# SyncE's order of issue in an attention batch: maxima first, loads for later batches last

## What was changed

In each call of attend, SyncE now issues for b_ = 0: the maxima out, Q of pair n+1, the maxima in, K of pair n+1; then the loads of qb and kr for pair n+2, of x, of the rows to scatter, and the store of the sums; and then the same four for b_ = 1. Before, qb, kr, x and the rows stood ahead of everything, and Q and K ahead of the maxima.

```diff
-            def load_main_operands(n, b_):
+            def load_queries(n, b_):
                 for term, part in enumerate((Q_HI, Q_HI, Q_LO)):
...
+
+            def load_keys(n, b_):
                 for term, part in enumerate((K_HI, K_LO, K_HI)):
...
             def attend(n, u, h):
                 w = 1 - u
-                if within(n, 0, PAIRS - 2):
-                    hold(sp, qbd_done, 8 * (n + 1), seen_sp)
-                    hold(sp, mx_ps, 16 * (n + 1), seen_sp)
-                    load_max_operands(n + 2, u)
-                if within(n, 0, PAIRS):
-                    need(sp, sum_stored[u], 16 * h)
-                    sp.dma_start(x_res[u], pair_of(x_v, n)).then_inc(xres_in[u], 16)
-                for pair, v, hp in sent_beside(n, u, h):
-                    if isinstance(n, int) and pair == 0:
-                        sp.wait_ge(routed, 1)
-                    need(sp, scattered[v], 128 * hp)
-                    sp.dma_start(stage[v], xd[:, bass.ds(pair * TP, TP), :]).then_inc(stage_in[v], 16)
                 for b_ in range(2):
-                    if within(n, 0, PAIRS - 1):
-                        need(sp, s_ps, 3 * (STEPS * n + 2 * b_ + 2))
-                        load_main_operands(n + 1, b_)
                     if within(n, -1, PAIRS - 1):
                         sp.wait_ge(mt_done, 2 * (n + 1) + b_ + 1)
                         sp.dma_start(m_dram[w, b_], mxt[:, b_, :]).then_inc(m_out[b_], 16)
+                    if within(n, 0, PAIRS - 1):
+                        need(sp, s_ps, 3 * (STEPS * n + 2 * b_ + 2))
+                        load_queries(n + 1, b_)
+                    if within(n, -1, PAIRS - 1):
                         sp.wait_ge(m_out[b_], 16 * (n + 2))
                         rows = m_dram[w, b_].rearrange("(r s g i) q -> s r (g i q)", r=2, s=2, g=G)
                         dst = qm[b_][PR_ROWS:PR_ROWS + 2].rearrange("s (r g) t -> s r (g t)", r=2)
                         sp.dma_start(dst, rows).then_inc(m_in[b_], 16)
-                    if b_ == 0 and within(n, 1, PAIRS + 1):
-                        sp.wait_ge(res_done, 2 * n)
-                        sp.dma_start(pair_of(acc_v, n - 1), x_res[w]).then_inc(sum_stored[w], 16)
+                    if within(n, 0, PAIRS - 1):
+                        load_keys(n + 1, b_)
+                    if b_ == 0:
+                        if within(n, 0, PAIRS - 2):
+                            hold(sp, qbd_done, 8 * (n + 1), seen_sp)
+                            hold(sp, mx_ps, 16 * (n + 1), seen_sp)
+                            load_max_operands(n + 2, u)
+                        if within(n, 0, PAIRS):
+                            need(sp, sum_stored[u], 16 * h)
+                            sp.dma_start(x_res[u], pair_of(x_v, n)).then_inc(xres_in[u], 16)
...
+                        if within(n, 1, PAIRS + 1):
+                            sp.wait_ge(res_done, 2 * n)
+                            sp.dma_start(pair_of(acc_v, n - 1), x_res[w]).then_inc(sum_stored[w], 16)
```

More of the change, by code:

```diff
@@ L409, in _ @@
             for b_ in range(2):
-                load_main_operands(0, b_)
+                load_queries(0, b_)
+                load_keys(0, b_)
             norm(18, 0, 9)
@@ L439, in attend @@
                         sp.dma_start(dst, rows).then_inc(m_in[b_], 16)
-                    if b_ == 0 and within(n, 1, PAIRS + 1):
-                        sp.wait_ge(res_done, 2 * n)
-                        sp.dma_start(pair_of(acc_v, n - 1), x_res[w]).then_inc(sum_stored[w], 16)
+                    if within(n, 0, PAIRS - 1):
[8 more added lines that the diff above has]
+                            sp.dma_start(x_res[u], pair_of(x_v, n)).then_inc(xres_in[u], 16)
+                        for pair, v, hp in sent_beside(n, u, h):
+                            if isinstance(n, int) and pair == 0:
+                                sp.wait_ge(routed, 1)
+                            need(sp, scattered[v], 128 * hp)
+                            sp.dma_start(stage[v], xd[:, bass.ds(pair * TP, TP), :]).then_inc(stage_in[v], 16)
+                        if within(n, 1, PAIRS + 1):
+                            sp.wait_ge(res_done, 2 * n)
+                            sp.dma_start(pair_of(acc_v, n - 1), x_res[w]).then_inc(sum_stored[w], 16)
             sweep(sp, attend, -1, 5, 11, 16)
```

## The program it belongs to

```python
xn = _layernorm(x, axis=-1)
x = x + _L0_attn_ref(xn, Wqkv, bqkv, Wproj, bproj) + _L0_ffn_ref(xn, w_router, wi, wo)

# _L0_attn_ref
q = q * rope + _rotate(q) * (1.0 - rope)
k = k * rope + _rotate(k) * (1.0 - rope)
att = jnp.einsum('bhtd,bhsd->bhts', q, k) * (1.0 / math.sqrt(DH))
att = jnp.where(causal, att, -jnp.inf)
att = jax.nn.softmax(att, axis=-1)
y = jnp.einsum('bhts,bhsd->bhtd', att, v)
return y.transpose(0, 2, 1, 3).reshape(b, t, d) @ Wproj.T + bproj

# _L0_ffn_ref: 8 groups, 8 experts, top 2, capacity 64
h = jax.nn.gelu(jnp.einsum('gech,ehf->gecf', expert_in, wi))
```

## The kernel as it stood

| | |
|---|---|
| median of 3 runs | 621.01 us (615.66 to 622.6) |
| the profiled execution | 621.49 us, its span 619.7 us |
| busy: PE, DVE, ACT, POOL | 482.5, 387.8, 315.0, 298.5 us |
| mean granted TensorE clock | 0.907 |
| chain that ended last | SyncE's queue 27%, DMA 24%, issue 16%, PE 12%, POOL 11%, DVE 6% |
| SyncE's waits for the maxima to land, 250 to 450 us | 32.0 us, 17 times |
| VectorE's waits for qb, 236 to 410 us | 8.1 us, 5 times |

### One profiled run, no edit

One profiled execution on the slowest core, in us unless ns is written; L12 is line 12 of the kernel. 1 busy time (PEld: TensorE's weight loads), 2 busy tenths in 40 slices (PEclk: granted clock), 3 DMA queues, 4 the chain that ended last, 5 costly groups with the idle time before them and its releaser, 6 DMA issues.

```text
span 619.7 us, 19904 instructions
## 1 busy us (share of the span) xinstructions
PE 482.5 (78%) x7206; PEld 379.3 (61%) x7206; DVE 387.8 (63%) x940; ACT 315.0 (51%) x536; POOL 298.5 (48%) x294
## 2 busy tenths in 40 slices
PE   3999996349869988888779869878798786987640
PEld 2545552237758777677668758767686664976540
DVE  3688775779977987688667876876586511222120
ACT  4677772206656665465555555655465573433300
POOL 5588885400003843352351542547757740565562
PEclk9999998558998999799898998997798998999985
DMA  5577778733343354344254255255454332878855
GB/s 169 157 202 207 210 222 179 207 83 80 87 82 90 78 140 123 86 121 117 57 148 119 56 131 138 59 139 138 99 137 101 94 97 65 199 162 184 210 91 148
DMA packets 149635, 80.77 MB, mean 130 GB/s; under 512 B 66033, under 2 KB 136387, under 8 KB 149268
## 3 DMA queue, kind: packets, MB, share of 16 engines
q1 hardware_dynamic: 140888, 75.88, 47.0%
q0 software_dynamic: 8704, 4.32, 5.1%
HBM read 52.12 MB, written 30.08 MB: 133 GB/s over the span
## 4 chain that ended last, share of the span: by engine, by line
SPq 27%; DMA 24%; issue 16%; PE 12%; POOL 11%; DVE 6%; ACT 2%; POOLq 1%; ACTq 0%; DVEq 0%
SPq L399 15%; DMA sum_rows<-xn,meta_i 10%; DMA maxima<-mxt 7%; SPq L393 4%; POOL shared L1097 4%; PE PS L609 4%; DVE mx L1007 3%; POOL parts L1100 3%; PE PS L555 2%; PE PS L587 2%; SPq L384 2%; POOL slot_rows L1160 2%; SPq L387 2%; DMA kb<-kown 2%; PE PS L584 1%
## 5 line engine op out<-in xcount | busy, mean ns | idle before, releaser
L1007 DVE TENSOR_REDUCE mx<-PS 128x4 f32<-128x1024 f32 (+7 forms) x256 | 185.1, 752 | 74.7 <-PE PS L557 73.0
L1160 POOL DMA_INDIRECT slot_rows<-stages x128 | 126.4, 987 | 43.0 <-issue 41.6
L555 PE MATMUL PS<-kr,qbd 96*128 96x224 f16 (+6 forms) x896 | 114.7, 228 | 23.7 <-DVE mx L1007 12.1
L584 PE MATMUL PS<-qm,kb 128*128 128x64 f16 x768 | 97.9, 200 | 32.8 <-DMA qm<-maxima 28.1
L557 PE MATMUL PS<-kr,qbd 128*128 128x32 f16 x1024 | 107.0, 185 | 1.4 <-issue 0.9
L778 ACT ACTIVATE shared<-PS 128x1024 f32<-128x1024 f32 x64 | 65.5, 1023 | 83.0 <-PE PS L584 82.9
L1107 POOL TENSOR_TENSOR shared<-shared,b_all 128x512 f32<-128x512 f32 x16 | 20.3, 1268 | 175.8 <-DMA shared<-x 175.8
L555 PEld LDWEIGHTS PS<-kr,qbd 96*128 96x128 f16 x896 | 81.2, 104 | 36.9 <-DVE mx L1007 15.6
L788 ACT ACTIVATE shared<-PS 128x1024 f32<-128x1024 f32 x64 | 65.6, 1024 | 54.7 <-PE PS L599 53.3
L609 PE MATMUL PS<-shared,vp 128*32 128x256 f32 (+3 forms) x2048 | 92.5, 326 | 0.0
L584 PEld LDWEIGHTS PS<-qm,kb 128*128 128x128 f16 x768 | 66.1, 103 | 39.2 <-issue 31.5
(11 more groups left out here) (106 smaller groups left out, 739.9 us busy)
## 6 DMA issues: line engine op xcount, KB each, us to landing
qk_parts<-parts SPq DMA_DIRECT2D x32, 256.0 KB, 2.7
qb<-qk_parts SPq DMA_DIRECT2D x48, 128.0 KB, 2.5
kr<-qk_parts SPq DMA_DIRECT2D x48, 128.0 KB, 2.8
qm<-qk_parts SPq DMA_DIRECT2D x96, 64.0 KB
kb<-qk_parts SPq DMA_DIRECT2D x192, 32.0 KB
stages<-xd SPq DMA_DIRECT2D x16, 268.0 KB, 3.8
x_in<-x SPq DMA_DIRECT2D x16, 256.0 KB, 3.2
xd<-xn SPq DMA_DIRECT2D x16, 256.0 KB, 3.3
```

Source lines behind the costliest of these rows:

```text
L555: nc.tensor.matmul(view[:, g, 0:CH * i], qbd[b_][0:KR_ROWS, g, i].rearrange("p h q -> p (h q)"), kr[v][0:KR_ROWS, b_, g, 0:CH * i], start= ...
L584: ins = nc.tensor.matmul(dst[:, 0:KQ], kb[b_][:, pr, c].rearrange("p s k -> p (s k)"), qm[b_][:, pr, q0:q0 + KQ], start=True, stop=True)
L1007: nc.vector.reduce_max(mx[:, b_, :, i], view[:, :, 0:CH * (i + 1)], AX).then_inc(mx_done, 1)
L1160: nc.gpsimd.indirect_dma_start(slot_dram, bass.IndirectOffsetOnAxis(ap=stage[v].bitcast(I32)[:, t, ROW + c:ROW + c + 1], axis=0), stage[v] ...
```

## Measured

Run time went up by 19.7%.

The kernel became slower: 743.56 us (median of 4 runs, 737.71 to 743.83) against 620.59 us (615.66 to 622.6) for the kernel before in the same comparison, a ratio of 1.1973 with an interval of 1.1881 to 1.2065. The profiled execution spans 741.6 us, with a mean granted TensorE clock of 0.835 (0.907 before).

A forecast was written before the change was run, and what follows sets the result against it. The loop was taken as SyncE and VectorE in turn: 11.2 + 8.5 + 10.6 = 30.3 us against 24.1, +87 over 14 batches, less some 4 at the end: 621 + 83 = 704 us, 8 times in 10 between 680 and 724.

The forecast's parts named there:

- The cause: SyncE's queue: qb loads moved behind the first half's maxima and K delay VectorE's qbd before the second half; slower by over 1%, chance 0.95.
- The length of the pause: First half's transpose to second half's start: 7.7 us until qb is issued, with 3.5 us of landing 11.2 us.
- +6.2 us for each of all 14 batches: Loop of SyncE and VectorE in turn: 30.3 us a batch against 24.1 before, in each batch that loads qb; +87 us.
- a relief: First half of the next batch: VectorE's 3.5 us wait for TensorE, caused by late maxima, goes; 14.1 us becomes 10.6.
- the 24.1 of the sum: Time of one batch before the change, taken as the base against the forecast 30.3 us.
- The second half: VectorE's second half of a batch, after the wait for qb: 8.5 us, read from the profile before (287.88 to 296.35).
- The first half of a batch: VectorE's first half of the next batch: 14.1 us before, less 3.5 us of waiting for TensorE, so 10.6 us.
- The relief of 4 us at the end: Last batch: no qb left to load and the earlier maxima help, some 4 us less.
- The rival: qb's lateness absorbed elsewhere, SyncE saves 2.8 us per batch over 15 batches, about 580 us; faster by over 1%, chance 0.03.

## Review

### Why the prediction was right on the direction and too low by 40 us

- **The cause: right, and shown.** A batch is one call of attend, and its first half ends with VectorE's transpose of the first sequence's maxima. The new order puts qb, which VectorE needs before the first reduction of the second half, behind this transpose, the trip of the maxima through DRAM and six K issues. VectorE's wait for qb rose from 14.9 to 156.9 us, and TensorE's wait for VectorE's maxima from 12.1 to 144.0 us. With the qb loads alone put back at the top the kernel took 629.24 us instead of 743.56; with qb and kr alone moved late in the old order it took 730.75 us; with qb merely ahead of K it took 673.45 us. All three follow the place of qb and not that of K.
- **The length of the pause: right.** 11.2 us were forecast from the first half's transpose to the start of the second half; 11.4 us were measured on average of the 14 batches (10.7 to 12.0). The Trainium skill, Perfetto Trace Analysis, section "Tensor Engine Instruction (MATMUL, LD_WEIGHTS)", says of VectorE that its instructions run strictly in order. The trace agrees: reductions that need no qb stand still behind the qbd (the spreading of qb) that does.
- **The step that failed: +6.2 us for each of all 14 batches.** It held a relief: VectorE's wait of some 3.5 us for TensorE in the first half, which late maxima cause, was to go in every batch. In the ten batches from 4 on it went: before the change VectorE waited 1.1 to 4.6 us for TensorE, once or twice, in the first halves of nine of them, and the stretch from a second half's transpose to the next first half's fell from 13.6 to 10.0 us. In batches 0 to 3 there was nothing to give back: they took 22.4 us each before the change, and not the 24.1 of the sum. TensorE's whole wait for late maxima from 140 to 240 us was 0.5 us, and these stretches took 48.0 us before and 48.3 us after (the long one between batches 1 and 2, with its waits of 5.1 and 1.7 us, is as long after the change, 16.9 for 16.1 us, so it is not the maxima that set it). The wait for qb was paid there in full: +12.6 us a batch, and +50.6 us for the four where 4 x 6.2 = 25 were forecast. This is the largest part of the miss. A smaller part of it is other work: in batches 0 and 1 VectorE also does the steps of the expert routing, between its reductions and so behind the wait for qb, and the second half took 11.8 and 12.3 us there against 10.1 from batch 4 on. The traces show both; no run isolated them.
- **The second half: mis-sized.** It was put at 8.5 us, the duration at TensorE's full clock. From batch 4 on it took 10.1 us on average (9.6 to 10.8). TensorE had paused before it, for 9.0 us in the batch shown, its granted clock fell from 1.00 to 0.50 (1.2 GHz), and it began the second half at that level. With extra matmuls through the pause the clock stayed at 1.00 in 7 of 14 batches, and in these the second half took 8.4 us. Over the 12 batches from 2 to 13, which have no routing, what the second halves took beyond 8.5 us adds up to 20 us. The kernel with 36 extra matmuls, whose clock was held in part of the batches, took 733.08 us, 10.5 us less (15.0 us between the profiled executions). The Trainium skill, TensorE: Matmul & The Clock Gate, section "The HAM clock gate", says that an idle TensorE falls to 1.2 GHz and regains 2.4 GHz only after it has been busy again; the windows of the trace show both: 0.50 once it had been idle, 0.50 still in its first 4 us of work, and 1.00 again later on.
- **The first half of a batch: right from batch 4 on.** Forecast 10.6 us, measured 10.0 us. With the term above, the period there is 31.5 us where 30.3 were forecast, and the ten batches gave +71.9 us where 62 were forecast.
- **The relief of 4 us at the end did not come:** from the last batch's transpose to the end it is 138.8 us before and 139.1 us after.
- Together: 83 us forecast, + 25.8 (first four batches) + 9.9 (other ten) + 4.3 (end) = 123 us, the measured difference.
- **The rival, that the order saves SyncE's time, held only in small and only once the rest was mended.** It put the saving at 2.8 us a batch and the time at some 580 us. With qb and x both back at the top the kernel took 615.42 us, 1.2% (0.3% to 2.2%) less than before. The late x load had cost 13.8 us (629.24 to 615.42), a term that the prediction lacked; in the changed kernel it was mostly hidden by the longer wait for qb.

### What to carry to other kernels

An order of issue on one queue is a priority list: before a load is moved back, find its first reader in program order on each engine, and ask what that engine would have to skip to go on. A load "for a later batch" can be the most urgent of all when an in-order engine spreads it in the middle of this batch. And price such a wait batch by batch: a saving counts only in those batches whose trace shows the wait that it removes, and the others pay the new wait in full. Add what TensorE loses at the lower clock after each pause.

### What was not expected of the hardware

- The issue of one K load (32 KB) held SyncE for 0.68 to 0.70 us, six of them for 4.8 to 4.9 us; that is longer than the 2.5 us in which a load of qb (128 KB) landed after its issue. The Trainium skill, DMA: Bandwidth & Descriptors, section "Issuing engines are not separate DMA queues", calls the time to initiate a DMA usually small relative to the DMA itself. One issue here is about a quarter of those 2.5 us; six in a row on one engine are twice as long, and they stood in the chain of waits.
- Six more matmuls in TensorE's program (42 instead of 36) turned a gain of 10.5 us into a loss of 13.4 us (756.95 against 743.56), with pauses of 3.2 to 3.4 us that no wait accounts for, at each of the four returns of TensorE's two-batch loop. Their cause stays open.
- After a pause the clock fell late and came back late: in one pause of the changed kernel TensorE idled from 356 us at 1.00, was at 0.50 from 360 us on, and still at 0.50 until 368.9 us, while fully busy from 364.9 us.
